# Eight products of ones on TensorE ahead of the two feed-forwards of a macaron block

**Profile.** The page is one execution under the profiler, slowest core; times in us unless marked ns, Lnnn a source line. Parts: engine busy times, 40 slices in busy tenths (PEclk is TensorE's granted clock), DMA queues, the critical chain, the costliest instruction groups (busy, mean ns, idle before and its releaser), DMA issues.

```text
span 777.0 us, 15840 instructions
## 1 busy us (share of the span) xinstructions
PE 702.9 (90%) x5880; PEld 369.7 (48%) x5880; DVE 596.0 (77%) x1921; ACT 403.5 (52%) x579; POOL 108.6 (14%) x90
## 2 busy tenths in 40 slices
PE   4999794849599999999999999999999886999998
PEld 3554373737234444444444444444444255554498
DVE  5667936569799999999999999999999337756411
ACT  2353231213147677777767776777677742353300
POOL 2202407051100000000000000000000002201752
PEclk9999896969579999999999999999999997999999
DMA  7002143364211010101011101100110000004463
GB/s 207 1 0 59 27 43 54 103 159 139 80 52 37 20 31 25 38 22 27 26 36 29 27 19 37 31 25 19 37 36 3 1 1 1 2 0 58 69 98 106
DMA packets 47249, 34.69 MB, mean 45 GB/s; under 512 B 13106, under 2 KB 46514, under 8 KB 47172
## 3 DMA queue, kind: packets, MB, share of 16 engines
q1 hardware_dynamic: 46596, 33.60, 18.6%
q10 hardware_dynamic: 576, 0.08, 0.1%
HBM read 23.01 MB, written 10.39 MB: 43 GB/s over the span
## 4 chain that ended last, share of the span: by engine, by line
PE 49%; DVE 13%; issue 11%; ACT 2%; DVEq 0%; ACTq 0%
PE ps L1019 46%; DVE mx L904 8%; PE ps L1024 4%; DVE mx L897 1%; ACT h_all L626 1%; DVE h_all L897 1%; DVE xn L707 1%; DVE wb L924 0%; DVE stats L695 0%; DVE mm_ L921 0%; DVE sg L839 0%; ACT osb L615 0%; DVE idle L895 0%; DVEq L132 0%; DVE mv L699 0%
## 5 line engine op out<-in xcount | busy, mean ns | idle before, releaser
L626 ACT ACTIVATE h_all<-ps 128x1024 f32<-128x1024 f32 (+3 forms) x384 | 291.2, 810 | 112.4 <-PE ps L1019 109.2
L904 DVE TENSOR_REDUCE mx<-ps 128x1 f32<-128x512 f32 (+2 forms) x352 | 223.0, 681 | 9.3 <-PE ps L1019 6.5
L1019 PE MATMUL ps<-ks,xnT_all 57*128 57x512 bf16 (+3 forms) x768 | 178.5, 336 | 14.3 <-DVE mx L897 6.4
L1019 PE MATMUL ps<-h_all,vb 128*32 128x512 f32 (+3 forms) x1536 | 163.9, 500 | 0.6 <-ACT osb L615 0.6
L1019 PE MATMUL ps<-xnT_all,ks 59*128 59x512 bf16 (+3 forms) x768 | 158.5, 331 | 3.5 <-ACT h_all L626 3.4
L897 DVE CUSTOM_DVE_ANT_0 h_all<-ps,mask_w 128x384 bf16<-128x384 f32 (+1 forms) x256 | 149.3, 618 | 2.5 <-issue 0.9
L1019 PEld LDWEIGHTS ps<-ks,xnT_all 57*128 57x128 bf16 x768 | 56.3, 94 | 142.1 <-DVE mx L897 65.1
L1019 PE MATMUL ps<-cb 64*128 64x64 bf16 (+3 forms) x1216 | 112.2, 214 | 0.0
L719 DVE TENSOR_TENSOR h_all<-ps,sg 128x512 f32<-128x512 f32 x80 | 55.1, 690 | 57.5 <-PE ps L1019 55.2
L565 ACT ACTIVATE sg<-ps 128x512 f32<-128x512 f32 x80 | 47.8, 597 | 99.0 <-PE ps L1019 91.5
L1019 PE MATMUL ps<-xnT_all,wu 128*128 128x512 f32 x160 | 86.6, 624 | 6.1 <-DVE h_all L719 6.1
(11 more groups left out here) (117 smaller groups left out, 528.3 us busy)
## 6 DMA issues: line engine op xcount, KB each, us to landing
xnT_all<-q_scr SPq DMA_DIRECT2D x64, 96.0 KB
attn<-sel_scr SPq DMA_DIRECT2D x16, 256.0 KB, 7.3
mask_odd<-sel_scr SPq DMA_DIRECT2D x16, 256.0 KB, 8.1
q_scr<-qp SPq DMA_DIRECT2D x8, 384.0 KB
ks<-k_scr SPq DMA_DIRECT2D x64, 48.0 KB
x<-in_x SPq DMA_DIRECT2D x8, 256.0 KB, 5.8
q_scr<-qp SPq DMA_DIRECT2D x8, 256.0 KB
out<-x SPq DMA_DIRECT2D x8, 256.0 KB, 4.6
```

The costliest lines, as they stand in the source:

```text
L626: act.activation(pr[:, (NSTEP * i + s) % PR_BUFS, p:HPG:SLOTS, lo:HALF], ps[:, b:b + 2, lo:HALF], ACT.Exp)\
L904: dve.tensor_reduce(m, src, AX.X, V.max).then_inc(a_out, 1)
L1019: return pe.matmul(o, l, r, start=start, stop=stop, skip_group_check=True)
```

**Timings so far.**

| what | value |
| --- | --- |
| time, median of 3 runs | 785.75 us (785.67 to 787.93) |
| the profiled execution's own time | 778.78 us |
| span of the profile | 777.0 us |
| mean granted clock of TensorE | 0.949 |
| PE busy | 702.9 us, 90% of the span |
| VectorE busy | 596.0 us, 77% |
| ScalarE busy | 403.5 us, 52% |
| PE, share of the chain that ended last | 49% |

**Reference program.**

```python
x = x + 0.5 * ffn(layernorm(x))      # top-2 routing, silu(x @ g.T) * (x @ u.T) @ d.T
x = x + attention(layernorm(x))      # softmax(q k / sqrt(8) + slope * rel, causal) v, then Wo
x = x + 0.5 * ffn(layernorm(x))      # the same weights again
```

**Patch.** PE issues three products of `ones` with `vb` as soon as GpSimd has written both, and five more between `out_proj` and the second `ffn_up`. Each writes 128 x 512 float32 numbers to bank 6, which nobody reads before the next up product overwrites them. The wait for `s_init` moves ahead of the wait for the small loads.

```diff
--- before.py
+++ after.py
@@ -82,6 +82,7 @@
 LAG, PR_BUFS = 2, 5
 
 BO_PARTS = 8
+WARM_FIRST, WARM_SECOND = 3, 5
 
 TILE_ORDER = [(c, i) for c in range(GROUPS) for i in (MT, *range(MT))]
 FRONT = (0, 1, 2, 2, 2, 2, 2, 2)
@@ -1282,13 +1283,20 @@
                 attention_T(0, 0)
                 over_groups(body)
 
+            def keep_running(n):
+
+                for _ in range(n):
+                    mm(bank(6), ones[:, :], vb.rearrange("p a k d -> p (a k d)"))
+
+            pe.wait_ge(s_init, 2)
+            keep_running(WARM_FIRST)
             pe.wait_ge(s_small, 16 * len(small_loads))
-            pe.wait_ge(s_init, 2)
             ffn_up(f1)
             pe.wait_ge(s_late, 16 * len(late_loads))
             ffn_down(f1, True)
             attention()
             out_proj()
+            keep_running(WARM_SECOND)
             ffn_up(f2)
             ffn_down(f2, False)
```

**After the run.** The edit hardly moved the run time (-0.4%).

| | median | runs |
| --- | --- | --- |
| before | 786.09 us | 20, 782.62 to 788.88 |
| after | 783.02 us | 20, 778.62 to 788.09 |

The ratio is 0.996, with a 95% interval of 0.9941 to 0.998: about 3 us faster. The longer runs were also those with the lower mean granted clock: in the kernel after it was 0.952 in the two shortest (778.62 and 779.2 us) and 0.935 in the longest (788.09).

What follows compares the result with a forecast made beforehand. The prediction took PE's clock, and VectorE's layer norm ahead of it, to bound both places. Gains of 1.7 us (second feed-forward) and 0.4 (start) gave 785.75 - 2.1 = 783.65, rounded to 783.7 us, range 775.5 to 787.0.

Steps and rivals of the forecast that it cites:

- the clock bounds both places: At the kernel's start and before the second feed-forward, PE's half clock costs at most 5.8 us each, 11.6 together.
- the products cost nothing: Five end near 649.8 us, ahead of transposes at 650.18; three end near 7.1 us, ahead of 8.3.
- the thin work behind the five: Transposes, a wait and 8-column router products before the second feed-forward's dense work; the clock probably falls there, only later.
- the full 5.8: Gain in us at the second feed-forward if the clock stayed up; given some chance, so 1.7 counted instead of 1.2.
- the term: Gain counted for the five products ahead of the second feed-forward: 1.7 us.
- The term of 0.4 us for the start: Gain counted for the three products at the start, with idle stretches behind them, 7.1 to 8.3 and 9.4 to 10.97.
- The way to the slower side: Five products at low clock last 8.5 us, not 4.3, delaying transposes about 1.5; about 788.5 us; chance of slower 0.09.

**Why the prediction was right, and where it was not.**

It forecast 783.7 us and the kernel took 783.02, against 786.09 before (ratio 0.996, 0.9941 to 0.998). The forecast leaned only slightly to "within 0.3%" (0.48 against 0.43 for faster); the ratio says 0.4% faster, and its interval reaches from 0.2 to 0.6%.

The main cause of the measured gain: the five products between the out-projection and the second feed-forward give PE dense work in a wait, and so shorten the stretch in which its clock is at 1.2 GHz. In the traces it was at half from 650.6 to 664.3 us before, and from 651.0 to 654.4 after; in all four traces without dense products in that wait it was at half for 10.2 to 13.7 us, and in both with the five alone for 3.4. With the five products alone the kernel took 782.5 us against 785.55 (ratio 0.9949, 0.9928 to 0.997). With products of 8 columns at the same places, which are the same instructions with nearly no work, it took 786.2 us (ratio 1.0005, 0.9986 to 1.0024), so neither the instruction list nor the earlier wait does it. Whether it takes the 512 columns, or only the time for which the products keep PE busy, no run tells apart. The Trainium skill's page "TensorE: Matmul & The Clock Gate", section "What's actually happening", says that "the default state is throttled, and activity releases the throttle". The traces agree: three products take 4.74 us as the first work of the kernel, where five of them take 4.46 behind the out-projection, and the clock falls after the dense work has ended (the three end at 6.8 us and it falls at 9.3, the five end at 646.9 and it falls at 651.0).

- **That the clock bounds both places, with at most 5.8 us in each, was right, as far as the runs can tell.** With two more products behind the first four transposes of the second feed-forward the clock stayed at full speed there and the kernel was 6.4 us faster than before by the medians (ratio 0.9915, 0.9894 to 0.9937, which is 5.0 to 8.3 us): the bound lies inside the interval, below the median. In the traces the stage up to the fourth group's transposes took 15.0 us instead of 18.7 to 20.8. With four products at the start and three behind its first transposes it was 3.8 us faster by the ratio and 5.1 us by the medians (0.9952, 0.993 to 0.9974).
- **That the products cost nothing was right.** In the trace the five end 0.44 us ahead of the transposes, the three 1.45 us ahead.
- **That the thin work behind the five lets the clock fall was right; the size behind it was not.** The prediction put the fall just ahead of the dense products, some 8.5 us after the out-projection; in the trace it came 8.4 us after it, at 651.0, with those products starting at 651.22. It said that the second transposes and the logits then take half of 2.47 us, "a gain of 1.2 us; with some chance of the full 5.8 I count 1.7"; they took 1.41 us, a gain of 1.1. What it left out is that the clock also came back sooner: it counted as if the clock, once down, cost the dense products as much as before, and it was back after 3.4 us instead of 10.2 to 13.7. By the timed runs the five alone are worth 3 us (medians) to 4 us (ratio), about twice the term. The likely reason, which was only read from the two traces with the five alone and not tested: falling later, the clock falls right where the dense gate and up products begin, which in the kernel before start 4.5 us after the fall.
- **The term of 0.4 us for the start was small and is not told apart from nothing.** It was small because PE idles between the three products and the dense work. With the three products alone the kernel took 785.9 us (ratio 0.9996, 0.9977 to 1.0015). That reason holds: in the trace with both changes the clock falls at 9.3 us, in the one with the three alone at 12.0, each time ahead of the logits and the up products; with the gaps filled it does not, and the gain appears.
- **The way to the slower side did not happen.** That way had the five products meet the clock low and hold back the transposes behind them; they met it high in each of the three traces that had them (4.46 us for the five).

So the total is nearer than its terms, and that is partly luck. The gain was forecast as 2.1 us and measured as 3.1: the second place gave 3 to 4 us where 1.7 were counted, the start gave nothing that can be seen where 0.4 were counted, and the sum began at 785.75 us, a median of three runs, where twenty runs give 786.09.

The forecast also did not see where the scatter comes from. The profiled execution of the kernel before, 778.78 us, lies below all of its 20 timed runs. A likely part of that is the scaling of the down weights on VectorE beside GpSimd's mask products. The seven traces of this study have 14 such scalings. In 11 the two met: the scaling took 4.7 to 8.6 us, with 6.1 to 6.6 us of idle PE behind it and the clock at half for 7 to 10 us. In three they did not: it took 1.0 us, with at most 2.4 us of idle PE behind it, and the clock did not fall there. One of these three is the second feed-forward of the profiled execution before. No run was made to take the meeting away, so how much of the 6 to 9 us of spread it explains stays open. So does why the clock comes back at different moments after the same program: at the start of the kernel before it was back at about 22.6 us, and in the two kernels that change only the second place, so that their start is the old one, at about 16.7 and 23.

**What to carry to other kernels.**

Where PE waits in front of a dense stage, look for the granted clock in the stage's first microseconds; half of the stretch at 0.50 in which PE is busy is the most that can be had, and products that nobody reads can buy it if they end before the operand arrives. Fill the gap right up to the dense work: here five products bought 3 us and two more behind the first transposes about 3 more by the medians (1.7 in the traces of that stage), while three at the start with gaps behind them bought nothing. When a gain is smaller than the spread of the runs, compare stages in the traces and medians of many runs, and look in the trace for a race between two engines that decides the rest.

**What the runs showed of the hardware.**

- The work in the products moved the fall of the clock, not their number: with five products of 128 x 512 in the wait it fell 8.4 us after the out-projection ended (651.0 against 642.6), with five of 128 x 8 5.3 us after it (649.6 against 644.3), and without any 4.6 to 5.2 us in three traces (650.6 against 645.45 in the kernel before).
- The clock can fall while PE is busy: in the kernel with the five products alone it fell at 654.5 us, after transposes and 8-column products had kept PE busy without a pause from 653.27, with 1.78 us of idle PE ahead of them.
- VectorE's scaling of a 128 x 128 tile in float32, SBUF to SBUF, took about 0.2 us a tile alone and 2.15 us beside a GpSimd product that took 2.1 us itself. In two traces less than a microsecond of phase made the difference: GpSimd began at 716.16 beside a scaling that began at 715.42 without harm, and at 708.67 beside one that began at 708.62 with 7.6 us of harm. The Trainium skill's page "SBUF — State Buffer", section "SBUF: two separate sides", says that the port pair the two engines share is an exclusive lock: of a VectorE operation in a two-port mode and a GpSimd operation, the one that starts first holds it for the whole instruction and the other waits. The rows agree: four operations in 6.51 us are one of 0.2 us and three that each waited for a GpSimd product of 2.1. No run here isolated it.
